# Attention in a decoder layer: products by V issued in pairs of key chunks

**Trace summary.** One profiled execution on the slowest core, in us unless ns is written; L12 is line 12 of the kernel. 1 busy time (PEld: TensorE's weight loads), 2 busy tenths in 40 slices (PEclk: granted clock), 3 DMA queues, 4 the chain that ended last, 5 costly groups with the idle time before them and its releaser, 6 DMA issues. The chain is left out here.

```text
span 3432.8 us, 56926 instructions
## 1 busy us (share of the span) xinstructions
PE 3145.6 (92%) x19234; PEld 2279.5 (66%) x19234; DVE 2335.4 (68%) x4173; ACT 1823.5 (53%) x3126; POOL 1072.7 (31%) x949
## 2 busy tenths in 40 slices
PE   6999899999999999969999699889999999958997
PEld 5777566666666666657777577768888888724443
DVE  5563788888888888845454488875444444599996
ACT  3342788888888888822222322232222222249995
POOL 3343422232222222234433345541100111015666
PEclk9999999999999999989999799999999999989999
DMA  6774322132212221255653634441111011211112
GB/s 213 243 242 173 105 64 60 58 92 63 61 58 85 70 62 58 96 182 184 224 181 113 214 119 137 131 150 50 44 44 32 31 44 31 90 46 50 62 50 74
DMA packets 239350, 350.52 MB, mean 102 GB/s; under 512 B 31792, under 2 KB 129104, under 8 KB 239184
## 3 DMA queue, kind: packets, MB, share of 16 engines
q1 hardware_dynamic: 208256, 290.41, 26.2%
q0 software_dynamic: 8912, 32.82, 2.9%
q10 hardware_dynamic: 22016, 25.17, 2.1%
HBM read 210.68 MB, written 137.64 MB: 101 GB/s over the span
## 5 line engine op out<-in xcount | busy, mean ns | idle before, releaser
L887 DVE CUSTOM_DVE_ANT_0 attend_scores<-attend_scores,attend_bias_table 128x1024 f32<-128x1024 f32 x512 | 630.2, 1231 | 163.9 <-PE attend_scores L741 160.5
L814 ACT ACTIVATE attend_probs<-attend_scores,attend_neg_max 128x1024 f32<-128x1024 f32 x512 | 571.6, 1116 | 140.2 <-DVE attend_neg_max L887 130.6
L753 PE MATMUL attend_turned<-ident,attend_probs 128*128 128x128 f32 x4096 | 556.5, 275 | 12.5 <-DVE attend_probsT L895 12.3
L753 PEld LDWEIGHTS attend_turned<-ident,attend_probs 128*128 128x128 f32 x4096 | 472.0, 140 | 121.1 <-DVE attend_probsT L895 30.3
L741 PE MATMUL attend_scores<-attend_k_stack,attend_q_stack 96*128 96x512 f32 x1024 | 372.6, 445 | 17.6 <-DMA attend_q_stack<-qk_parts 14.5
L822 ACT COPY attend_probsT<-attend_turned 128x512 f32<-128x512 f32 x640 | 359.5, 583 | 24.0 <-PE attend_turned L753 22.5
L2235 DVE TENSOR_TENSOR cross_ffn_h_lo<-cross_ffn_hidden,cross_ffn_h_hi 128x512 fp32r<-128x512 f32 x128 | 104.5, 822 | 340.0 <-ACT cross_ffn_h_hi L2126 339.4
L768 PE MATMUL attend_out_acc<-attend_probsT,attend_v_in 128*32 128x256 f32 x4096 | 312.9, 389 | 0.7 <-DVE attend_out_full L905 0.7
L703 POOL TENSOR_TENSOR attend_out_parts<-attend_out_full,attend_out_parts 128x256 fp32r<-128x256 f32 x64 | 46.6, 728 | 845.8 <-ACT attend_out_parts L829 845.8
L741 PEld LDWEIGHTS attend_scores<-attend_k_stack,attend_q_stack 96*128 96x128 f32 x1024 | 153.9, 189 | 175.0 <-issue 157.5
L895 DVE COPY attend_probsT<-attend_turned 128x512 f32<-128x512 f32 x384 | 263.4, 686 | 1.0 <-PE attend_turned L753 1.0
(11 more groups left out here) (296 smaller groups left out, 6673.6 us busy)
## 6 DMA issues: line engine op xcount, KB each, us to landing
qk_parts<-qkv_qk_out SPq DMA_DIRECT2D x64, 512.0 KB, 3.2
attend_k_stack<-qk_parts SPq DMA_DIRECT2D x192, 128.0 KB, 2.5
attend_q_stack<-qk_parts SPq DMA_DIRECT2D x192, 128.0 KB, 2.7
qkv_wq_raw<-L_ffn_w POOLq DMA_DIRECT2D x16, 1024.0 KB, 7.7
o_parts<-attend_out_parts ACTq DMA_DIRECT2D x64, 256.0 KB, 2.5
carried_o_in<-o_parts SPq DMA_DIRECT2D x32, 512.0 KB, 6.3
qkv_x_in<-x SPq DMA_DIRECT2D x8, 1024.0 KB, 5.7
v_rows<-qkv_v_out SPq DMA_DIRECT2D x32, 256.0 KB, 3.4
```

Source lines behind the costliest of these rows:

```text
L753: last = pe.transpose(turned[:, x, c], probs[:, i % 2, k * P:(k + 1) * P], ident[:, :])
L814: act.activation(probs[:, i % 2], scores[:, i % 2], ACT.Exp, bias=neg_max[:, i % 4:i % 4 + 1], scale=-1.0, accum_out=den[:, qg % 2, j, h:h ...
L887: dve.tensor_tensor_reduce(scores[:, i % 2], scores[:, i % 2], bias_table[:, h, at:at + T], -1.0, BIG, ALU.add, ALU.min, neg_max[:, i % 4: ...
```

**Timings so far.**

| | before |
|---|---|
| time, median of 3 runs | 3435.34 us |
| the profiled execution, its own time | 3434.41 us |
| its span | 3432.8 us |
| PE busy, whole span | 92% |
| DVE, ACT busy, whole span | 68%, 53% |
| PE busy from 994.4 to 1063.8 us (four groups of the attention) | 68.70 of 69.40 us |
| DVE, ACT busy in the same stretch | 57.18, 60.88 us |
| granted TensorE clock in the same stretch | 1.00 |
| products by V (L768) | 4096 instructions, 379 ns median |

**Reference program.**

```python
qkv = (x @ Wqkv + bqkv).reshape(B, L, 3, n_heads, head_dim)
q, k, v = (qkv[:, :, 0], qkv[:, :, 1], qkv[:, :, 2])
scores = jnp.einsum('bqhd,bkhd->bhqk', q, k) / math.sqrt(head_dim)
scores = scores + slopes[None, :, None, None] * bias[None, None]
probs = jax.nn.softmax(scores, axis=-1)
out = jnp.einsum('bhqk,bkhd->bqhd', probs, v).reshape(B, L, D)
return out @ Wout + bout
```

**Modification.** In a unit k of a group (k from 0 to 7) the kernel before issues chunk k - 1 for k of 1 to 7, and chunk 7 as well at k = 7, so unit 0 has none and unit 7 has two. The kernel after issues two chunks at k = 1, 3, 5 and 7 and none in the other units. The number of products, their operands and all other instructions are the same.

```diff
                     if exists(turn, qg, 1):
-                        if k > 0:
-                            times_v(turn, qg, k - 1)
-                        if k == PER_GROUP - 1:
-                            times_v(turn, qg, k)
+                        if k % 2 == 1:
+                            for c in range(k - 1, k + 1):
+                                times_v(turn, qg, c)
                         if k == 3:
                             turn_den(turn, qg)
```

**Outcome.** Run time went up by 0.73%.

The kernel after takes 3461.06 us (median of 4 runs, 3457.59 to 3461.88), the kernel before 3435.99 us in the runs beside it (median of 4, 3433.7 to 3438.01). The ratio is 1.0073 with a 95% interval of 1.006 to 1.0086: 25 us slower. It lies inside the predicted range.

What follows compares the result with a forecast made beforehand. The prediction took a ring of scores, maximum, VectorE's copy, transposes and pair to bound the attention: 4 x 4.41 = 17.64 us a group, at most 17.84 against 17.35, so 19 to 31 us more over 64 groups: 3464 us, range 3449 to 3474.

Steps and rivals of the forecast that it cites:

- Joined chunks are cheaper for TensorE: Attention, TensorE's order: two joined chunks took 1.00 us up to the next scores, but TensorE isn't what ends last there.
- The pattern was already in the trace of before: Units 7, 0 and 1 of each group before: pair, none, products again; 4.41 us from pair to products, against 4.31 average.
- No slack in the ring: Attention: scores, maximum, copy, transposes and pair close on themselves four times a group, fixed by engine order; 4 x 4.41 = 17.64 us.
- The transposes of the denominators: Behind unit 3's pair they hold back the next scores too; their loads take 0.20 us, so 17.84 us a group at most.
- The sum: Attention: about 0.3 to 0.5 us more than 17.35 us a group, 19 to 31 us over 64 groups; nothing outside changes.
- The other side: Attention: VectorE's copy slips ahead, stretches lose 0.41 us idle; 16.20 us a group, 3362 us; faster by over 0.2%: chance 0.08.

**Why the prediction was right.**

The forecast was 3464 us with a range of 3449 to 3474; measured were 3461.06 us, 25 us (0.73%) slower than before. The cause that it gave is the one that the experiments show.

**The main cause.** Issuing two chunks of the products by V together delays the scores that come next. VectorE takes its work in order, so its copy of an already finished half of transposes stands behind the maximum of those late scores, and TensorE's next transposes stand behind that copy. From one pair to the next this chain takes 4.41 us in plain stretches, while TensorE alone would need 3.93 us (measured with the wait taken away). The kernel before needed 17.35 us for a group of eight units, the kernel after 17.78 us. With the copy taken off the chain in two of four stretches (ScalarE does it, and VectorE does another one instead) those stretches fell to 3.93 us, the group to 16.85 us and the kernel from about 3463 to 3403 us. With one chunk of each pair issued ahead of the transposes and the other behind them, the wait vanished from all four stretches and the kernel took 3417.76 us, though TensorE needed 4.16 us for two units in that order. The exchange of copies did nothing in the kernel before (ratio 0.9998), and moving a copy that isn't on the chain did nothing in the kernel after (1.0077 against 1.0073, both relative to the kernel before).

**Joined chunks are cheaper for TensorE.** The prediction said so and set it aside, since TensorE wouldn't be what ends last. Both hold. A pair costs 1.00 us up to the next scores, a single chunk 0.57; a stretch of two units without the wait is 3.93 us instead of about 4.21. That is a gain of nearly 0.3 us for two units, and a wait of 0.48 us ate it and took another 0.2 us. In the group the three new stretches grew by 0.07, 0.18 and 0.18 us; the first grew less because it had taken 4.34 us before, for a reason that was not taken apart.

**The pattern was already in the trace of before.** The prediction took the one place in each group where a pair was followed by a unit without products, measured 4.41 us from the pair to the next products, and said that four such stretches would close into a ring. The kernel after shows 4.41, 4.57, 4.39 and 4.41 us, and 16 waits of TensorE for the copy over the length of four groups instead of 5.

**No slack in the ring.** The prediction's argument was that every link is fixed by an engine's order. The links, from the pair to the next scores, to the maximum, to VectorE's copy, to the second half of the transposes and to the next pair, measured 1.00, 0.93, 1.15, 0.74 and 0.59 us in the first new stretch, the same as in the old one. In the other two they were the same within 0.03 us, apart from the transposes of the denominators.

**The transposes of the denominators.** They were put at up to 0.20 us behind the pair of unit 3; that stretch is 0.16 us longer than the plain one. The group came out at 17.78 us where 17.84 were the stated most.

**The sum.** The forecast was 19 to 31 us over 64 groups; 64 x 0.43 is 27.5 us, and the attention grew by 27.2 us in the trace. The forecast of 3464 us itself stood 29 us above the kernel before, in the upper part of that sum. The medians of the whole kernel differ by 25.1 us; the other stages differed by 4.0 us between the two profiled executions, for no reason that the change gives.

**The other side.** The prediction's way to a faster kernel, in which VectorE's copy no longer comes behind the late maximum, was priced by losing 0.41 us in a stretch. It didn't happen by itself, as the 16 waits show, but where the copy was moved by hand a stretch lost 0.48 us. So it was the right rival, slightly undersized.

**What to carry to other kernels.**

When a change regroups an engine's work, look for one place where the trace already shows the new grouping and measure the distance from there to the next such place over all engines, not the busy time that the grouping saves. An in-order engine turns a delay of one input into a delay of everything queued behind it, so before two pieces are joined, ask what is next in each queue that they hold back; here a tile that was finished, by its modelled end, waited 0.47 us behind the maximum of scores that had come late. And if a ring like this appears, moving one link to an engine with room can be worth more than undoing the change: the same number of copies on each engine, exchanged between units, made the kernel 1.05% faster than before.

**What the runs showed of the hardware.**

The cost of a chunk of products (four heads side by side in the array) depends on its neighbours. TensorE's weight loads for the scores sat idle for 0.41 us wherever they came right behind products by V, whether these were one chunk or two, and the distance to the next scores was 0.57 us behind one chunk and 1.00 us behind two. Two units without the wait are 3.93 us with a pair and 4.21 us with two singles. The saving in TensorE's order was thus 0.28 us for each pair, more than the 0.14 us that the two distances alone (2 x 0.57 - 1.00) would suggest. The rest lies at the transposes: the scores follow them after 0.79 us in the kernel after (1005.24 to 1006.03), the products by V only after 0.97 us in the kernel before. A pair makes one such switch less in two units, 0.18 us by these rows, which with the 0.14 us makes 0.32 us, near the 0.28 us seen. This is a sum over distances; no run varied the switch alone. The timeline of the kernel before:

```profile
1013.17 0.74 PE L741 MATMUL attend_scores<-attend_k_stack,attend_q_stack 96*128 96x512 f32 x2
...
1013.74 1.04 PE L753 MATMUL attend_turned<-ident,attend_probs 128*128 128x128 f32 x8
...
1014.71 0.64 PE L768 MATMUL attend_out_acc<-attend_probsT,attend_v_in 128*32 128x256 f32 x8
...
1015.28 0.73 PE L741 MATMUL attend_scores<-attend_k_stack,attend_q_stack 96*128 96x512 f32 x2
```

The Trainium skill, page "Perfetto Trace Analysis", section "Tensor Engine Instruction (MATMUL, LD_WEIGHTS)", says that the ends of matmuls in a profile are estimated and not observed; the trace fits that, since the product above ends by its row at 1015.35 while the next scores start at 1015.28, though such an overlap doesn't prove it. Distances between starts are the safer measure.
